# Attention units ordered by heads instead of by query tiles, and a re-ordered last block

## What was changed

By heads: in the first three steps of every four, the units run head by head, four query tiles each, and only the fourth keeps the old order. A stack is loaded once its last use in the step before is past and its projections are made. Four units that share a multiplication with the values are then four tiles of one head, and are stored so. At the start, only head 0's stack is loaded from the first jobs as they land; the other three follow whole. In the tail, the output projections of tiles 2 and 3 take their last chunk of features from the buffers in which it was made (`o_hi`, `o_lo`) and not by way of memory; the tiles are loaded in pairs, the first projection stands one unit later and the second behind the last values, and the early gate chunks cover two tiles, not three. VectorE's two own blends stand ahead of the side job of their unit.

```diff
+def by_heads(i):
+    return i % NG != NG - 1
+def unit_of(n):
+    i, r = divmod(n, STEP)
+    outer, inner = divmod(r, G)
+    return (i, inner, outer) if by_heads(i) else (i, outer, inner)
+def last_use(i, h):
+    return STEP * i + (G * h + G - 1 if by_heads(i) else STEP - G + h)
+def stack_at(i, h):
+    b, tb, g = i // (NQB * NG), i // NG % NQB, i % NG
+    made = max(JOB_SLOT[p] or 0 for p, (jb, jg, m, jt) in enumerate(JOBS)
+               if (jb, jg) == (b, g) and m < MATS and (m % 2 == 1 or jt == tb))
+    return max(last_use(i - 1, h) + 1, made + 4 + h)
...
     def scores(pe, n, a):
-        i, q, h = n // STEP, n // G % QT, n % G
-        if n in (0, 2):
-            pe.wait_ge(stack0_in[a][n // 2], 144)
-        elif i and q == 0 and a == 0:
-            pe.wait_ge(stack_in[h], 96 * i)
+        i, q, h = unit_of(n)
+        if n == 0:
+            pe.wait_ge(stack0_in[a], 144)
+        elif q == 0 and a == 0:
+            pe.wait_ge(stack_in[h], 96 * (i + (h > 0)))
...
     def values(pe, s, qn, part_):
-            for h in range(G):
-                last = nc.tensor.matmul(pv_bank[h * DH:(h + 1) * DH, :], v_st[:, c, h * DH:(h + 1) * DH],
-                                        mixT[:, (G * qn + h) % T_RING, c, :], start=c == 0, stop=c == SC - 1)
+            for k in range(G):
+                h = unit_of(G * qn + k)[2]
+                last = nc.tensor.matmul(pv_bank[k * DH:(k + 1) * DH, :], v_st[:, c, h * DH:(h + 1) * DH],
+                                        mixT[:, (G * qn + k) % T_RING, c, :], start=c == 0, stop=c == SC - 1)
...
     def last_project(pe, tt):
         pe.wait_ge(exped[tt // 2], UNITS)
-        pe.wait_ge(l_o_in[tt], 32)
+        pe.wait_ge(l_o_in[tt // 2], 32)
+        direct = tt >= 2
+        if direct:
+            pe.wait_ge(o_lo_ok, NQ - QT + tt + 1)
...
+                stationary = made[:, tt % 2, :] if direct and c == KC - 1 else op[:, c, tt * P:(tt + 1) * P]
...
     def tensor_program(pe):
-            if u in (UNITS + 1, UNITS + 2):
-                last_project(pe, u - UNITS - 1)
+            if u == UNITS + 2:
+                last_project(pe, 0)
+        last_project(pe, 1)
+        last_flip(pe, 0)
         last_project(pe, 2)
-        last_flip(pe, 0)
         last_flip(pe, 1)
+        last_project(pe, 3)
         last_flip(pe, 2)
-        last_project(pe, 3)
         last_hidden(pe, 0, l_early)
+        last_hidden(pe, 1, l_early)
         last_flip(pe, 3)
-        last_hidden(pe, 1, l_early)
         last_hidden(pe, 2, l_early)
...
     def load_stack(sp, i, h):
-        if h == 0:
+        if h == (i == 0):
             wait_for_stores(sp, b, g, (0, 2), (tb,))
             wait_for_stores(sp, b, g, (1, 3), (0, 1))
-        sp.wait_ge(scored[1], STEP * i - G + h + 1)
+        if i:
+            sp.wait_ge(scored[1], last_use(i - 1, h) + 1)
...
     def sync_program(sp):
-            if u >= STEP - G + 1 and (u - STEP + G - 1) % STEP < G and (u + G - 1) // STEP < NSTEP:
-                load_stack(sp, (u + G - 1) // STEP, (u - STEP + G - 1) % STEP)
+            for i in range(1, NSTEP):
+                for h in range(G):
+                    if u == stack_at(i, h):
+                        load_stack(sp, i, h)
```

More of the change, by code:

```diff
@@ L303, in main_block @@
     o_lo_ok = sem("a_o_lo_ok")
-    stack0_in = [[sem(f"a_stack0_in{a}{k}") for k in range(2)] for a in range(2)]
+    stack0_in = [sem(f"a_stack0_in{a}") for a in range(2)]
     lam_in = sem("a_lam_in")
@@ L354, in main_block @@
     out_stored = sem("f_out_stored")
-    l_o_in = [sem(f"l_o_in{tt}") for tt in range(QT)]
-    l_res_in = sem("l_res_in")
+    l_o_in = [sem(f"l_o_in{k}") for k in range(2)]
+    l_res_in = [sem(f"l_res_in{k}") for k in range(2)]
     l_projected = sem("l_projected")
@@ L375, in main_block @@
     l_hidden_banks = [(6, 7), (0, 1), (2, 3)]
-    l_early = slice(0, (QT - 1) * P)
-    l_late = slice((QT - 1) * P, QB)
+    l_early = slice(0, QB // 2)
+    l_late = slice(QB // 2, QB)
     l_down_bank = [4, 5, 2, 3]
@@ L552, in last_project @@
         pe.wait_ge(exped[tt // 2], UNITS)
-        pe.wait_ge(l_o_in[tt], 32)
+        pe.wait_ge(l_o_in[tt // 2], 32)
+        direct = tt >= 2
+        if direct:
+            pe.wait_ge(o_lo_ok, NQ - QT + tt + 1)
         k = 0
-        for op, wp in ((tail.o_hi, ffn.wo_hi), (tail.o_hi, ffn.wo_lo), (tail.o_lo, ffn.wo_hi)):
+        for op, made, wp in ((tail.o_hi, o_hi, ffn.wo_hi), (tail.o_hi, o_hi, ffn.wo_lo), (tail.o_lo, o_lo, ffn.wo_hi)):
             for c in range(KC):
-                last = nc.tensor.matmul(psum[:, tt, :], op[:, c, tt * P:(tt + 1) * P], wp[:, c, :], start=k == 0, stop=k == 3 * KC - 1)
+                stationary = made[:, tt % 2, :] if direct and c == KC - 1 else op[:, c, tt * P:(tt + 1) * P]
+                last = nc.tensor.matmul(psum[:, tt, :], stationary, wp[:, c, :], start=k == 0, stop=k == 3 * KC - 1)
                 k += 1
@@ L574, in last_hidden @@
         elif tokens == l_early:
-            pe.wait_ge(l_y_lo_ok, QT - 1)
+            pe.wait_ge(l_y_lo_ok, 2)
             if f == 0:
@@ L981, in last_residual @@
     def last_residual(dve, tt):
-        dve.wait_ge(l_res_in, 16)
+        dve.wait_ge(l_res_in[tt // 2], 16)
         dve.wait_ge(l_projected, tt + 1)
@@ L1016, in vector_tail @@
     def vector_tail(dve):
[L1017 to L1025, removed]
+        last_residual(dve, 1)
+        for tt in range(QT - 1):
+            last_y_lo(dve, tt)
+            last_normalise(dve, 0, tt + 1)
+            if tt + 2 < QT:
+                last_residual(dve, tt + 2)
+        last_y_lo(dve, QT - 1)
         for f in range(FC):
@@ L1053, in vector_program @@
             take_lo(dve, p, psum[:, 4 + p % 4, :])
-        dve.wait_ge(const_ok, 6)
+        dve.wait_ge(const_ok, 7)
         for u in range(END):
@@ L1068, in vector_program @@
                         take_o_lo(dve, SLOT[u - 2][1])
-            if u in (UNITS + 3, UNITS + 4):
-                last_residual(dve, u - UNITS - 3)
+            if u == UNITS + 3:
+                last_residual(dve, 0)
+            if 1 <= u <= UNITS and blended_by_vector(u - 1):
+                blend_dve(dve, u - 1)
             vector_take(dve, u - 1)
@@ L1073, in vector_program @@
                 last_normalise(dve, 0, 0)
-            if 1 <= u <= UNITS and blended_by_vector(u - 1):
-                blend_dve(dve, u - 1)
             for k in range(3 * TERN_CHUNKS):
@@ L1127, in gpsimd_program @@
         pool.wait_ge(lam_in, 16)
-        nc.gpsimd.tensor_scalar(factors[:, :, 2].rearrange("p (g q h) -> p g q h", g=NG, q=QT),
-                                lam_raw[:].rearrange("p (g h) -> p g h", g=NG).unsqueeze(2).to_broadcast([P, NG, QT, G]),
+        others = (NG - 1) * G
+        nc.gpsimd.tensor_scalar(factors[:, 0:others * QT, 2].rearrange("p (h q) -> p h q", q=QT),
+                                lam_raw[:, 0:others].unsqueeze(2).to_broadcast([P, others, QT]),
                                 -1.0, 1.0, ALU.mult, ALU.mult).then_inc(const_ok, 1)
-        pool.wait_ge(const_ok, 6)
+        nc.gpsimd.tensor_scalar(factors[:, others * QT:, 2].rearrange("p (q h) -> p q h", q=QT),
+                                lam_raw[:, others:].unsqueeze(1).to_broadcast([P, QT, G]),
+                                -1.0, 1.0, ALU.mult, ALU.mult).then_inc(const_ok, 1)
+        pool.wait_ge(const_ok, 7)
         for u in range(END):
@@ L1191, in wait_for_stores, with load_first_stack @@
             sp.wait_ge(stored[r], 32 * len(range(r, needed + 1, 2)))
-    def load_first_stack(sp, p, pair):
+    def load_first_stack(sp, p):
         _, _, m, tb = JOBS[p]
@@ L1198, in load_first_stack @@
         tokens = slice(tb * 512, (tb + 1) * 512)
-        heads = slice(2 * pair, 2 * pair + 2)
         sp.wait_ge(stored[p % 2], 32 * (p // 2 + 1))
         for slot, lo in enumerate(parts):
-            sp.dma_start(stack[slot * DH:(slot + 1) * DH, heads, a, tokens].bitcast(F32),
-                         qk[0, m, lo, pair * 2 * DH:(pair + 1) * 2 * DH, tokens].rearrange("(h d) t -> d h t", h=2)).then_inc(stack0_in[a][pair], 16)
+            sp.dma_start(stack[slot * DH:(slot + 1) * DH, 0, a, tokens].bitcast(F32), qk[0, m, lo, 0:DH, tokens]).then_inc(stack0_in[a], 16)
     def load_stack(sp, i, h):
         b, tb, g = i // (NQB * NG), i // NG % NQB, i % NG
-        if h == 0:
+        if h == (i == 0):
             wait_for_stores(sp, b, g, (0, 2), (tb,))
             wait_for_stores(sp, b, g, (1, 3), (0, 1))
-        sp.wait_ge(scored[1], STEP * i - G + h + 1)
+        if i:
+            sp.wait_ge(scored[1], last_use(i - 1, h) + 1)
         for stack, kind, parts, tokens in ((q_st, 0, (0, 0, 1), slice(tb * QB, (tb + 1) * QB)), (k_st, 1, (0, 1, 0), slice(0, S))):
@@ L1224, in store_o @@
         sp.wait_ge(o_lo_ok, qn + 1)
-        i, q = qn // QT, qn % QT
+        i, q, h = unit_of(G * qn)
+        f0, t0 = i % NG * P, i // NG * QB
         for k, stage in enumerate((o_hi, o_lo)):
```

(34 more changed lines are left out.)

## What the kernel has to compute

```python
def _L0_attn_ref(x, q1_w, k1_w, q2_w, k2_w, v_w, o_w, lambda_param):
    q1 = _heads(x @ q1_w.T, B, S)      # k1, q2, k2, v alike
    ...
    attn1 = softmax(einsum('bhqd,bhkd->bhqk', q1, k1) / scale)
    attn2 = softmax(einsum('bhqd,bhkd->bhqk', q2, k2) / scale)
    out = einsum('bhqk,bhkd->bhqd', attn1 - lam * attn2, v)
    out = out.transpose(0, 2, 1, 3).reshape(B, S, D_MODEL)
    return out @ o_w.T
def _L0_ffn_ref(x, w1, w3, w2):
    ...                                # w1q, w3q, w2q: ternary
    g = silu(x @ w1q.T) * (x @ w3q.T)
    return g @ w2q.T
x = layernorm(x + _L0_attn_ref(x, ...))
x = layernorm(x + _L0_ffn_ref(x, ...))
```

## Baseline

| what | before |
|---|---|
| median of 3 runs (lowest to highest) | 1269.79 us (1267.55 to 1274.73) |
| profiled execution, its own time | 1266.38 us |
| its span | 1264.5 us |
| TensorE matmul busy | 1189.3 us, 94% |
| ScalarE busy | 1026.6 us, 81% |
| VectorE busy | 998.2 us, 79% |
| GpSimd busy | 974.9 us, 77% |
| mean granted TensorE clock | 0.990 |

### Its profile

One profiled execution on the slowest core, in us unless ns is written; L12 is line 12 of the kernel. 1 busy time (PEld: TensorE's weight loads), 2 busy tenths in 40 slices (PEclk: granted clock), 3 DMA queues, 4 the chain that ended last, 5 costly groups with the idle time before them and its releaser, 6 DMA issues.

```text
span 1264.5 us, 30573 instructions
## 1 busy us (share of the span) xinstructions
PE 1189.3 (94%) x11482; PEld 946.3 (75%) x11482; DVE 998.2 (79%) x1857; ACT 1026.6 (81%) x2009; POOL 974.9 (77%) x649
## 2 busy tenths in 40 slices
PE   9898999899989999779999999999999999998898
PEld 8687787688767778568778778787787787786653
DVE  3587787887989887679889889898888897988543
ACT  3687788878888888689889899898898998999330
POOL 1577787767878879698889888888898898899122
PEclk9899999999999999999999999999999999999999
DMA  8769768686695875927081717162634436250300
GB/s 264 227 208 255 237 186 246 208 209 178 187 292 177 233 234 157 295 82 178 19 184 60 168 51 179 46 159 60 157 88 108 112 87 140 61 133 18 109 1 34
DMA packets 134466, 190.50 MB, mean 151 GB/s; under 512 B 14384, under 2 KB 74800, under 8 KB 133936
## 3 DMA queue, kind: packets, MB, share of 16 engines
q1 hardware_dynamic: 134320, 188.55, 54.8%
HBM read 133.83 MB, written 54.66 MB: 149 GB/s over the span
## 4 chain that ended last, share of the span: by engine, by line
PE 55%; ACT 12%; DMA 12%; SPq 8%; DVE 7%; issue 6%; POOL 0%; ACTq 0%; POOLq 0%; DVEq 0%
PE psum L435 13%; PE psum L422 11%; PE psum L448 10%; DMA k_st<-qk_parts 9%; PE psum L479 7%; ACT e L643 6%; SPq L1214 5%; PE psum L529 4%; DVE nmax L817 3%; ACT mixT L651 3%; PE psum L516 3%; PE psum L587 3%; PE psum L504 2%; PE psum L598 2%; SPq L1181 1%
## 5 line engine op out<-in xcount | busy, mean ns | idle before, releaser
L817 DVE TENSOR_REDUCE nmax<-psum 128x1 f32<-128x1024 f32 x512 | 624.2, 1220 | 159.7 <-PE psum L435 156.9
L643 ACT ACTIVATE e<-psum,nmax 128x1024 f32<-128x1024 f32 x512 | 583.1, 1139 | 87.0 <-DVE nmax L817 82.8
L1095 POOL TENSOR_TENSOR e<-e 128x1024 f32<-128x1024 f32 x254 | 603.4, 2375 | 21.2
L1092 POOL TENSOR_SCALAR e<-e,coef 128x1024 f32<-128x1024 f32 x254 | 284.4, 1120 | 174.3 <-DVE coef L828 171.3
L435 PE MATMUL psum<-k_st,q_st 96*128 96x512 f32 x1024 | 364.5, 437 | 46.0 <-ACT e L643 22.3
L651 ACT ACTIVATE mixT<-psum 128x512 f32<-128x512 f32 x512 | 319.5, 624 | 61.5 <-PE psum L448 59.1
L448 PEld LDWEIGHTS psum<-ident,e 128*128 128x128 f32 x2048 | 257.9, 141 | 69.6 <-issue 1.2
L448 PE MATMUL psum<-ident,e 128*128 128x128 f32 x2048 | 309.2, 273 | 0.2 <-ACT mixT L651 0.2
L435 PEld LDWEIGHTS psum<-k_st,q_st 96*128 96x128 f32 x1024 | 170.7, 193 | 94.7 <-ACT e L643 32.2
L479 PE MATMUL psum<-mixT,v_st 128*32 128x128 f32 x4096 | 138.1, 276 | 0.2
L479 PEld LDWEIGHTS psum<-mixT,v_st 128*32 128x32 f32 x4096 | 104.1, 109 | 21.8 <-issue 17.6
(11 more groups left out here) (109 smaller groups left out, 1263.5 us busy)
## 6 DMA issues: line engine op xcount, KB each, us to landing
k_st<-qk_parts SPq DMA_DIRECT2D x180, 256.0 KB, 6.3
q_st<-qk_parts SPq DMA_DIRECT2D x192, 128.0 KB, 4.1
q_raw<-in_wff SPq DMA_DIRECT2D x48, 352.0 KB, 4.5
qk_parts<-p_out_lo SPq DMA_DIRECT2D x64, 256.0 KB, 3.5
qk_parts<-p_out_hi SPq DMA_DIRECT2D x64, 256.0 KB, 3.9
p_w_raw<-in_w SPq DMA_DIRECT2D x40, 256.0 KB, 4.5
v_st<-v_rows SPq DMA_DIRECT2D x16, 512.0 KB, 4.1
w_ternary<-q_tern SPq DMA_DIRECT2D x24, 176.0 KB, 4.8
```

What stands on the lines that cost most here:

```text
L643: nc.scalar.activation(e[:, n % E_RING, a, :], score_bank[a].rearrange("p b k -> p (b k)"), ACT.Exp, bias=nmax[:, a, n % 2:n % 2 + 1], acc ...
L817: nc.vector.tensor_reduce(nmax[:, a, n % 2:n % 2 + 1], score_bank[a], axis=AX.XY, op=ALU.max, negate=True).then_inc(maxed[a], 1)
L1092: nc.gpsimd.tensor_scalar(e[:, n % E_RING, 1, :], e[:, n % E_RING, 1, :], coef[:, n % SUMS:n % SUMS + 1], 1.0, ALU.mult, ALU.mult).then_in ...
L1095: nc.gpsimd.tensor_tensor(e[:, n % E_RING, 0, :], e[:, n % E_RING, 0, :], e[:, n % E_RING, 1, :], ALU.add).then_inc(blended_pool, 1)
```

## Measured

Faster: a run takes 0.85% less time than it did.

The changed kernel takes 1258.7 us (median of 4 runs, 1257.88 to 1260.25) against 1269.91 us (now also of 4 runs): ratio 0.9915, 95% interval 0.9889 to 0.9941. It is faster by 11 us; 24 us were forecast, and the time lies above the forecast range (1235 to 1257).

A forecast was written before the change was run, and what follows sets the result against it. The prediction took TensorE to bound the kernel and summed 16 us of stack waits, 3 of clock and 5 in the tail to 24 us off 1269.8: 1246 us, range 1235 to 1257.

The forecast's parts named there:

- TensorE bounds the kernel: Whole kernel: in an undisturbed stretch TensorE is busy 251.76 of 260 us, ScalarE 239.68, so TensorE's waits are time lost.
- the last block, counted as 5 us: Tail: last heads taken where made and earlier gate chunks remove 3.9 us idle and 1.7 us clock, counted as 5.
- the waits for the stacks go: Group changes: TensorE waits 23.5 us for stacks; the order by heads removes 16 us of it.
- the first wait of 3.15 us: Start, before unit 0's second scores: this stack wait stays, as it hangs on the first projections' round trip.
- 16 us of stack waits removed: Group changes: 16 of the 20.3 us of stack waits after the first go, counted in full as time gained.
- 16 + 3: Order by heads: 16 us of stack waits removed plus 3 us of clock regained.
- the 3 us of clock: Between 100 and 140 us: clock at 0.91 loses 3.6 us through stalls, of which 3 are counted as regained.
- The rival that was named: SyncE's queue: stack loads awaiting projections hold back stores, projections lose buffers, TensorE waits; about 1280 us, chance 0.02 slower.

## Afterwards

### Why the gain was half of the forecast

The main cause: the stack loads after the first step are 71 MB of the kernel's 190 MB of transfers (190 with them, 119 without), and the change moves them earlier without making them fewer. The scores no longer wait for their stacks, but other transfers now wait behind them: projection stores, projection weights, the values. TensorE then waits for these. With all later stack loads left out, the old order takes 1242.2 us and the new one 1240.5 us; with them, 1269.9 and 1258.7 us. So the loads cost 28.5 us in the old order and still 20 us in the new (by ratios). Only the difference, some 8 us, was gained there. Some 2 us seem to have been lost again, which is within the intervals: without the later stacks the changed kernel is ahead of the old order by 0.9754/0.9776, 2.8 us, though its last block alone is worth 5. The traces put that loss mostly at the start, where after sixteen units it is 2.3 us behind the old order.

**Right: TensorE bounds the kernel, and its waits are lost time.** In a quiet stretch it is busy 254.1 of 260 us after the change. Between the two profiled executions its idle time fell by 7.4 us (69.4 to 62.0) and its busy time rose by 1.4, which makes the 6 us between their spans. Without the later stacks it is busy all of 100 to 140 us at full clock, in either order.

**Right: the last block, counted as 5 us.** The old kernel with the new last block alone took 1266.06 us against 1270.24, a ratio of 0.9961 or 5.0 us (3 to 7 by the interval). After the change TensorE is busy 12.85 of 13 us between 1187 and 1200 us where it was 9.14, at full clock where it was at 0.87.

**Right: the waits for the stacks go.** The forecast had 16 us of them removed. TensorE's waits for them fell from 23.5 us to 0.5, the first wait of 3.15 us too, which the forecast had kept.

**Wrong: the step from "16 us of stack waits removed" to "16 us gained".** The sum took each wait for what its transfer's own lateness cost, as if the other transfers had room. The others were priced at nothing. They had no room: the DMA engines' busy share was 0.98 between 100 and 140 us before, and it is 1.01 after. In that stretch TensorE is busy 35.30 us after the change and was busy 35.43 before. A wait of 3.23 us for a stack became one of 4.70 us for exponentials, which ScalarE could not start, because it stood 5.87 us until an earlier projection had been stored and its buffer was free; that store landed 11.6 us after its issue, behind stack loads. At 547 us a wait of 6.1 us for the values is new: they were issued behind the feed-forward weights and an early stack load, and landed after 18.3 us. ScalarE also waits 4.2 us for projection weights behind the first step's stacks, which costs TensorE 4.6 us at 56 us. In all, TensorE's waits for exponentials rose by 14.1 us (22.3 to 36.4), and with the 6.1 us for the values they took back 20 of the 23 us of stack waits in these two traces. Moving the loads alone shows that their place does part of it: with the stacks of the later steps loaded by need, the wait at 121 us goes, and the kernel takes 1255.5 us; with two of the first step's four stacks moved behind the weights as well, 1250.1 us. Even then a new wait of 6 us appears, at 250 us, where VectorE waits 8.5 us for a stored chunk of ternary weights. So part of the forecast gain came with a better place for the loads. About 10 us from there to the 1240.5 us without the later loads went with the loads themselves; whether a still better place would win some of them was not tried.

The order by heads has thus 5.8 us by the ratios (0.9915/0.9961; 2 to 10 us with their intervals) where the forecast had 16 + 3.

**Wrong: the 3 us of clock.** The forecast counted them as coming back with the stalls between 100 and 140 us. The granted clock there is 0.91 before and after, since TensorE still stands idle as long, and it is 1.00 where the later stacks were left out or spread. Elsewhere it fell with the new waits: from 0.96 to 0.77 between 40 and 60 us and from 1.00 to 0.68 between 540 and 560 us, and over the profiled executions from 0.990 to 0.983. The clock followed the waits, as the forecast had it, but the waits stayed.

**The rival that was named**, loads that hold back the stores behind them so that projections lose their buffers, is near to what happened: ScalarE's waits for stored projections rose from 12.2 us to 17.1, and the longest from 2.9 to 5.9. The stores were not held by loads that stood waiting for their own projections, as the rival had it (SyncE waited 0.2 us in all for stores ahead of the later stack loads), but by the bytes of loads issued ahead of them. It was judged as the way to a slower kernel, and slower had 2 in 100; it came true in part, and took back part of the gain, not all.

The Trainium skill says, in "DMA: Bandwidth & Descriptors", section "Queues, rings and completion order", that on each DMA engine the descriptors of a queue are consumed in the order of their ring. The trace is in line with it: the values' 512 KB, issued behind 5.4 MB, took 18.3 us to land where the median is 5.6 us. The section "Issuing engines are not separate DMA queues" of that page says that transfers started from several engines run on the same 16 DMA engines; by that, issuing the stacks from another engine would not have taken their bytes out of the others' way. No run here shows it, nor what a second queue would do to the order in which they land.

What stays open: why the wait for the values takes 3.9 us in the trace where only the first step's loads were moved, and 6.1 us in that of the change itself. Traces of single executions differ by some us (3.0 us at the start and up to 7.5 us at the last unit, with the same code up to there), so gains of 2 to 4 us in one stretch are not settled by one trace each.

### What to carry to other kernels

In a stretch where the DMA engines were full, a wait for a transfer was not won by issuing that transfer as early as possible; it was handed to whatever was queued behind it. Look at the DMA share of the stretch first, and price the transfer by leaving it out (with its wait) in one run: here that gave 28.5 us where the waits by name were 20. A prefetch with slack is better issued nearer to its need and behind what is more urgent (1250.1 us here, where as early as possible took 1258.7), and the stretches that it moves into must have room.

### What the runs showed of the hardware that was not expected

Issuing a transfer can itself take long when transfers are piled up. In the changed kernel's timeline of SyncE, one row is the issue of a single 64 KB store:

```profile
532.32 0.51 SPq L1265 DMA_DIRECT2D o_T<-o_hi  x1
532.88 8.22 SPq L1265 DMA_DIRECT2D o_T<-o_lo  x1
541.26 3.64 SPq L1292 DMA_DIRECT2D t_o_hi<-o_T  x1
```

An issue takes 0.4 to 0.5 us in most rows; this one took 8.22 us and the next 3.64 us, in the stretch in which the values were 18.3 us in landing. With only two of the first step's stacks moved, the same two took 4.31 and 4.25 us. In the kernel before no issue took over 2.3 us, and in the changed kernel without the later stack loads none over 1.6. So here the pile of loads delayed not only what stood behind it in the queue, but the engine that issues everything else.
